# Two groups' Q ahead of K and V, column-piece casting loads, and x and raw weights in four gapped pieces of SBUF

### Which function is being tuned?

```python
x = L0_attn_x                                   # 16 x 2048 x 1024, f32
xn = layernorm(x)
q = elu(xn @ Wq.T) + 1;  k = elu(xn @ Wk.T) + 1;  v = xn @ Wv.T      # 16 heads of 64
kv = einsum('bhnd,bhne->bhde', k, v);  ks = k.sum(n)                 # sums over the whole sequence
att = einsum('bhnd,bhde->bhne', q, kv) / max(q . ks, 1e-6)
local = three-tap convolution of xn along the sequence, per channel, + conv_b
s = (att + local) @ Wp.T + bp
# fp4_linear(a, w): a and w are both rounded to FP4 in blocks of 16 (scale = max|block| / 6), then a @ w.T
h = silu(fp4_linear(xn, w_gate)) * fp4_linear(xn, w_up)              # 2816 channels
g = silu(fp4_linear(h, w_down))
out = x + s * g
```

### What was edited?

The units of Q of the groups 0 and 1 come first, then K and V of both. `wq`, `wk`, `wv` and `wp` are taken from plain transposed matrices by casting loads of GpSimd (f32 in HBM to bf16 in SBUF) of 256 or 512 columns, and these are issued at other places of the program. `X` and `W` get four pieces of 256 floats with a gap of 4 floats behind each, so that x, raw weights and the output move in packets of 1024 bytes. The times at which x of the next groups is normalized and turned are moved, and the transposes of the down weights stand at other places around the seam of the two stages.

```diff
     def unit(u):
 
...
         g_, l = u // UPG, u % UPG
-        if g_ in (0, NG - 1):
+        if u < 2 * UPG:
+
+            if u < 16:
+                return "q", u, 0, u // 8
+            return "kkvv"[u % 4], (u - 16) // 4, u % 2, (u - 16) // 16
+        if g_ == NG - 1:
 
             if l < 8:
-                return "q", l, 0
-            return "kkvv"[(l - 8) % 4], 4 * g_ + (l - 8) // 4, l % 2
+                return "q", 8 * g_ + l, 0, g_
+            return "kkvv"[(l - 8) % 4], 4 * g_ + (l - 8) // 4, l % 2, g_
         i, r = l // 6, l % 6
-        return ("q", 2 * i + r // 3, 0) if r % 3 == 0 else ("kv"[r % 3 - 1], 4 * g_ + i, r // 3)
+        return ("q", 8 * g_ + 2 * i + r // 3, 0, g_) if r % 3 == 0 else ("kv"[r % 3 - 1], 4 * g_ + i, r // 3, g_)
...
+
+    states_after = {last_of["v", i] + 2: i for i in range(NT - 1)}
+
+    sums_at, stats_at, norm_at, turn_at = {}, {}, {}, {}
+    for i in range(4, NT):
+        g_, k = i // 4, i % 4
+        if g_ == 1:
+            u0, at = 0, ((0, 1, 3, 4), (1, 4), (2, 3, 5, 6), (2, 3, 5, 6))
+        elif g_ == 2:
+            u0, at = UPG, ((0, 2, 11, 13), (3, 14), (9, 10, 16, 17), (10, 11, 17, 18))
+        else:
+            u0, at = (g_ - 1) * UPG, ((0, 2, 9, 11), (3, 12), (5, 6, 14, 15), (6, 7, 15, 16))
+        sums_at.setdefault(u0 + at[0][k], []).append(i)
+        norm_at.setdefault(u0 + at[2][k], []).append(i)
+        turn_at.setdefault(u0 + at[3][k], []).append(i)
+        if k % 2:
+            stats_at.setdefault(u0 + at[1][k // 2], []).append(i // 2)
...
-        X = sb("X", [P, 3, D])
+
+        X = sb("X", [P, 3, D // PIECE, PIECE + 4])
...
-        wq = sb1("wq", [P, KC, KC, P], BF16)
-        wk = sb1("wk", [P, 2, KC, 512], BF16)
-        wv = sb1("wv", [P, 2, KC, 512], BF16)
+        wq = sb1("wq", [P, KC, D], BF16)
+        wk = sb1("wk", [P, KC, D], BF16)
+        wv = sb1("wv", [P, KC, D], BF16)
...
-        W = sb1("W", [P, 3, D])
+        W = sb1("W", [P, 3, D // PIECE, PIECE + 4])
...
+        def pieces(buf, k, width=D):
+
+            return buf[:, k, 0:width // PIECE, 0:PIECE]
+
+        def cut(ap):
+
+            return ap.rearrange("p (a b) -> p a b", b=PIECE)
+
...
-                y.sig(e.dma_start(out=X[:, k % 3, :], in_=x_t[t]), s_x[k % 3])
+                y.sig(e.dma_start(out=pieces(X, k % 3), in_=cut(x_t[t])), s_x[k % 3])
...
-                y.sig(e.dma_start(out=W[:, t % 3, 0:sw], in_=wsrc[kind][c * P:(c + 1) * P, s0:s0 + sw]), s_w[t % 3])
+                y.sig(e.dma_start(out=pieces(W, t % 3, sw), in_=cut(wsrc[kind][c * P:(c + 1) * P, s0:s0 + sw])), s_w[t % 3])
...
+                for k in turn_at.get(u, []):
+                    turn_xn(k)
+                    if nload < NT + 2:
+                        load_x(nload)
+                        nload += 1
+                if g_ + 1 < NG and l == 20:
+                    store_xn(g_ + 1)
...
                 if g_ == NG - 1:
-                    if l in (10, 12, 14, 16):
-                        turn_wd(l - 10)
                     if l == 0:
                         y.wait_ge(s_halo, 2 * n_seq)
                         load_xhc(0)
                         load_xhc(1)
-                    if l % 3 == 2:
-                        q = l // 3
-                        store_loc(q)
-                        if q + 2 < CLEAD:
-                            load_xhc(q + 2)
+                    if l % 3 == 2 and l // 3 + 2 < CLEAD:
+                        load_xhc(l // 3 + 2)
+                    if l in (11, 14, 17, 20):
+                        turn_wd((l - 11) // 3 * 2)
+                    if l % 3 == 0 and l:
+                        store_loc(l // 3 - 1)
+            store_loc(CLEAD - 1)
...
+            for gk in (8, 10, 12):
+                turn_wd(gk)
             for j in range(NT + 1):
                 if j:
                     turn_h(j - 1, 2)
+                if j == 1:
+                    turn_wd(20)
...
-                    if j == 0:
-                        for gk in (8, 10, 12):
-                            turn_wd(gk)
...
+                    if j == 0:
+                        turn_wd(14)
...
                     if j == 0:
-                        for gk in range(14, DC, 2):
-                            turn_wd(gk)
+                        turn_wd(16)
...
+                    if j == 0:
+                        turn_wd(18)
...
-                job_max(v, n, W[:, n % 3, 0:sw], sw)
+                job_max(v, n, pieces(W, n % 3, sw), sw)
...
@@ -955,10 +1002,10 @@
                     if m >= 2:
...
-                if g_ + 1 < NG:
-                    i0 = 4 * (g_ + 1)
-                    if l in (0, 2, 9, 11):
-                        sums(i0 + (0, 2, 9, 11).index(l))
-                    if l in (5, 6, 14, 15):
-                        norm(i0 + (5, 6, 14, 15).index(l))
-                elif l % 3 == 1:
+                for k in sums_at.get(u, []):
+                    sums(k)
+                for k in norm_at.get(u, []):
+                    norm(k)
+                if g_ == NG - 1 and l % 3 == 1:
                     conv_products(a, l // 3)
...
+            def load_cols(dst, src, c0, w, s_done):
+
+                g.sig(e.dma_start(out=dst[:, :, c0:c0 + w], in_=src[:, c0:c0 + w].rearrange("(c p) d -> p c d", p=P)), s_done)
...
-            load_blocks(wq, wqT_d, 0, 2, s_wq[0])
+            load_cols(wq, wqT_d, 0, 256, s_wq[0])
...
             stats(0)
-            load_blocks(wq, wqT_d, 2, 4, s_wq[1])
+            load_cols(wq, wqT_d, 256, 256, s_wq[1])
             stats(1)
+            slot(1)
+
+            for k in range(2):
+                g.wait_ge(s_tx[k], 2)
             for k in (2, 3):
-                load_blocks(wq, wqT_d, 2 * k, 2 * k + 2, s_wq[k])
-            slot(1)
-            g.wait_ge(s_xn, 4)
-            for k in range(2):
-                load_blocks(wk, wkT_d, k, k + 1, s_wk[k])
+                load_cols(wq, wqT_d, 256 * k, 256, s_wq[k])
             slot(2)
             for k in range(2):
-                load_blocks(wv, wvT_d, k, k + 1, s_wv[k])
+                load_cols(wk, wkT_d, 512 * k, 512, s_wk[k])
             for n in range(3, LEAD):
                 slot(n)
             for u in range(NU):
                 g_, l = u // UPG, u % UPG
-                if g_ + 1 < NG and l in (3, 12):
-                    stats(2 * (g_ + 1) + (l == 12))
+                for k in stats_at.get(u, []):
+                    stats(k)
+                if u in (5, 6):
+                    load_cols(wv, wvT_d, 512 * (u - 5), 512, s_wv[u - 5])
...
-                        for k in range(4):
-                            load_rows(wp, wpT_d, k, s_wp)
+                        load_cols(wp, wpT_d, 0, 256, s_wp)
...
                     job_out(g, n, D)
+                    if j == 0:
+                        load_cols(wp, wpT_d, 256, 256, s_wp)
                     n = job_h(j, 2)
                     job_product(g, n, yv(n)[:, 0:SEGS[2][1]], SEGS[2][1])
+                    if j == 0:
+                        for k in (2, 3):
+                            load_cols(wp, wpT_d, 256 * k, 256, s_wp)
```

More of the change, by code:

```diff
@@ L32 @@
 UPG = 24
+PIECE = 256
 NQ = 3
@@ L84, in build_program @@
     x_d = nc.dram_tensor("x", [S_TOK, D], F32, kind="ExternalInput").ap()
-    wqT_d = nc.dram_tensor("wqT", [P, KC, KC, P], F32, kind="ExternalInput").ap()
-    wkT_d = nc.dram_tensor("wkT", [P, 2, KC, 512], F32, kind="ExternalInput").ap()
-    wvT_d = nc.dram_tensor("wvT", [P, 2, KC, 512], F32, kind="ExternalInput").ap()
+    wqT_d = nc.dram_tensor("wqT", [D, D], F32, kind="ExternalInput").ap()
+    wkT_d = nc.dram_tensor("wkT", [D, D], F32, kind="ExternalInput").ap()
+    wvT_d = nc.dram_tensor("wvT", [D, D], F32, kind="ExternalInput").ap()
     wpT_d = nc.dram_tensor("wpT", [D, D], F32, kind="ExternalInput").ap()
@@ L141, in unit @@
         g_, l = u // UPG, u % UPG
-        if g_ in (0, NG - 1):
+        if u < 2 * UPG:
[3 more added lines that the diff above has]
+        if g_ == NG - 1:
             if l < 8:
-                return "q", l, 0
-            return "kkvv"[(l - 8) % 4], 4 * g_ + (l - 8) // 4, l % 2
+                return "q", 8 * g_ + l, 0, g_
+            return "kkvv"[(l - 8) % 4], 4 * g_ + (l - 8) // 4, l % 2, g_
         i, r = l // 6, l % 6
-        return ("q", 2 * i + r // 3, 0) if r % 3 == 0 else ("kv"[r % 3 - 1], 4 * g_ + i, r // 3)
+        return ("q", 8 * g_ + 2 * i + r // 3, 0, g_) if r % 3 == 0 else ("kv"[r % 3 - 1], 4 * g_ + i, r // 3, g_)
     kq_before = [0] * (NU + 1)
     v_before = [0] * (NU + 1)
-    last_of = {}
+    first_of_group, last_of_group, last_of = {}, {}, {}
     for u in range(NU):
-        kind, i, h = unit(u)
+        kind, i, h, g_ = unit(u)
         kq_before[u + 1] = kq_before[u] + (kind != "v")
@@ L157, in build_program @@
         last_of[kind, i] = u
-    def states_after(u):
-        return [i for i in range(max(0, 4 * (u // UPG) - 1), 4 * (u // UPG) + 4) if last_of["v", i] + 2 == u]
+        last_of_group[g_] = u
```

(84 more changed lines are left out.)

### What did one profiled run look like?

One profiled execution on the slowest core, in us unless ns is written; L12 is line 12 of the kernel. 1 busy time (PEld: TensorE's weight loads), 2 busy tenths in 40 slices (PEclk: granted clock), 3 DMA queues, 4 the chain that ended last, 5 costly groups with the idle time before them and its releaser, 6 DMA issues.

```text
span 1656.5 us, 26465 instructions; the slowest of 8 cores (1643.8 to 1656.5 us)
## 1 busy us (share of the span) xinstructions
PE 1468.5 (89%) x7488; PEld 692.0 (42%) x7488; DVE 1158.2 (70%) x1852; ACT 733.1 (44%) x1210; POOL 999.5 (60%) x675
## 2 busy tenths in 40 slices
PE   0488888887887749999999999999999999999997
PEld 0133333333333314454445444544444444444443
DVE  1487877787883437777777777777777777777764
ACT  3266556666555414443444344434443444343221
POOL 3366656566665436676667666756775676666443
PEclk9899999999999979999999999999999999999999
DMA  9986686897884494455444544554455445544432
GB/s 173 230 224 187 194 212 177 214 217 182 212 209 96 92 166 102 95 105 120 88 95 107 119 88 95 109 117 89 94 111 115 91 94 110 114 92 91 89 75 53
DMA packets 400369, 217.02 MB, mean 131 GB/s; under 512 B 341344, under 2 KB 375136, under 8 KB 399712
## 3 DMA queue, kind: packets, MB, share of 16 engines
q1 hardware_dynamic: 388736, 198.55, 53.7%
q0 software_dynamic: 2272, 8.39, 3.6%
q10 hardware_dynamic: 9216, 8.39, 1.6%
HBM read 110.15 MB, written 47.97 MB: 95 GB/s over the span
## 4 chain that ended last, share of the span: by engine, by line
PE 62%; DVE 11%; issue 8%; DMA 6%; ACT 5%; POOL 4%; SPq 4%; ACTq 0%; DVEq 0%; POOLq 0%
PE psGU L714 36%; PE psD L690 18%; PE psGU L742 6%; DVE Y L358 4%; POOL O L384 3%; DVE Y L360 3%; DVE bscale L340 2%; SPq L450 2%; ACT expo L957 2%; DMA X<-x 2%; DMA xqf<-O 1%; ACT xqf L904 1%; PE psGU L768 1%; DMA qfm_d<-qst 1%; PE psGU L744 1%
## 5 line engine op out<-in xcount | busy, mean ns | idle before, releaser
L384 POOL TENSOR_TENSOR O<-Y,bscale 128x768 bf16<-128x768 f32 (+1 forms) x196 | 367.9, 1877 | 308.0 <-DVE Y L360 308.0
L376 ACT ACTIVATE psC<-Y 128x512 f32<-128x512 f32 (+1 forms) x392 | 218.5, 574 | 501.6 <-POOL Y L367 325.4
L367 POOL TENSOR_TENSOR Y<-Y,brs 128x1024 f32<-128x1024 f32 (+1 forms) x127 | 237.0, 1866 | 265.7 <-DVE brs L351 262.7
L714 PE MATMUL psGU<-wgT_q,xqf 128*128 128x512 bf16 (+1 forms) x1536 | 338.9, 364 | 28.3 <-DMA xqf<-O 18.7
L714 PE MATMUL psGU<-wuT_q,xqf 128*128 128x512 bf16 (+1 forms) x1536 | 336.1, 362 | 0.0
L690 PE MATMUL psD<-wdT_q,hqfm 128*128 128x512 bf16 x1408 | 326.1, 380 | 1.5 <-DMA hqfm<-O 1.5
L360 DVE SCALAR_TENSOR_TENSOR Y<-psC,Y 128x512 f32<-128x512 f32 (+1 forms) x392 | 260.5, 665 | 41.6 <-DVE Y L358 0.9
L358 DVE SCALAR_TENSOR_TENSOR Y<-psC,Y 128x512 f32<-128x512 f32 (+1 forms) x392 | 257.1, 656 | 43.5 <-ACT psC L376 39.5
L714 PEld LDWEIGHTS psGU<-wgT_q,xqf 128*128 128x128 bf16 x1536 | 149.4, 98 | 184.0 <-issue 32.9
L714 PEld LDWEIGHTS psGU<-wuT_q,xqf 128*128 128x128 bf16 x1536 | 150.6, 98 | 154.9 <-issue 1.7
L690 PEld LDWEIGHTS psD<-wdT_q,hqfm 128*128 128x128 bf16 x1408 | 135.4, 98 | 154.4 <-issue 3.5
(11 more groups left out here) (70 smaller groups left out, 1312.9 us busy)
## 6 DMA issues: line engine op xcount, KB each, us to landing
X<-x SPq DMA_DIRECT2D x63, 512.0 KB, 4.8
out<-X SPq DMA_DIRECT2D x32, 512.0 KB, 2.7
W<-wg SPq DMA_DIRECT2D x22, 512.0 KB, 5.0
W<-wu SPq DMA_DIRECT2D x22, 512.0 KB, 5.8
xhc<-xnfm_d SPq DMA_DIRECT2D x64, 128.5 KB, 2.7
W<-wd SPq DMA_DIRECT2D x16, 512.0 KB, 6.8
qfm_d<-qst ACTq DMA_DIRECT2D x64, 128.0 KB, 3.4
xnfm_d<-xnfm SPq DMA_DIRECT2D x8, 1024.0 KB, 6.3
```

What stands on the lines that cost most here:

```text
L367: g.sig(g.e.tensor_tensor(yv(n)[:, 0:width].rearrange("p (b k) -> p b k", k=16), src.rearrange("p (b k) -> p b k", k=16), brs[:, n % 2, 0: ...
L376: a.sig(a.e.activation(c[:, 0:w], yv(n)[:, lo:lo + w], AF.Abs, scale=SHIFT), s_abs)
L384: g.sig(g.e.tensor_tensor(O[:, n % 3, 0:width].rearrange("p (b k) -> p b k", k=16), yv(n)[:, 0:width].rearrange("p (b k) -> p b k", k=16), ...
L714: ins = e.matmul(psGU[:, 2 * pr + k, 0:cw], xqfm[j % 2][:, kc, :], w[:, kc, c0:c0 + cw], start=(kc == 0), stop=(kc == KC - 1))
```

### How fast was the old version?

| | us |
|---|---|
| time, median of 3 runs | 1660.42 (1657.24 to 1669.72) |
| the profiled execution: time | 1658.06 |
| the profiled execution: span of its slowest core (core 1) | 1656.5 |
| spans of the eight cores | 1643.8 to 1656.5 |
| busy: TensorE matmul / VectorE / GpSimd / ScalarE | 1468.5 / 1158.2 / 999.5 / 733.1 |
| TensorE's first wait, for the turned x (`xnfm`) | 51.9 |
| DMA: moved, and packets | 217.02 MB, 400369 |

### What did the forecast say?

TensorE was taken as the bound over the long middle, with gains only where it stands behind transposing DMAs at the start and the stage seam. Terms: 16 - 3 + 11 + 2 - 3 = 23 us, from 1660 to 1637 us, range 1618 to 1656.

### Did it help?

Slower: a run takes 1.1% more time than it did.

The changed kernel takes 1680.83 us (median of 4 runs, 1679.11 to 1683.48): it is slower. The ratio to the kernel before is 1.0112, with a 95% interval of 1.006 to 1.0164, or 19 us. Forecast were 1637 us and a gain of 23. (The ratios here are of undisturbed runs alone, so they can differ from a quotient of medians.)

What follows compares the result with a forecast made beforehand.

Steps and rivals of the forecast that it cites:

- Sixteen Q units give time for the rest; some of the gain, 3 us, is lost: Start of the first stage: Q units cover the later weight pieces; waits for these cost 3 us of the 16 gained.
- 16 - 3: Kernel start: first matmul at about 36 instead of 52 us gains 16 us, less 3 us of waits for later weights.
- The early start: Kernel start: with weight loads held back, transposes land by 35 us, first matmul at about 36 instead of 52: 16 us.
- Estimate 3 us lost: First stage: x and raw weights in four times as many packets, and longer GpSimd descriptor work before its statistics, lose 3 us.
- The way to the other side: First stage: small packets cost 10 to 15% more DMA time, raw weights fall behind, some 35 us longer, about 1672 us.
- 11 of these 13.8 us: Seam of the stages: down-weight transposes moved ahead of the loop and spread win 11 of 13.8 us of next-token transpose delay.
- 2 us: Last group, where TensorE has 22.07 of 30 us: reordering gives 2 us.
- The middle: 1000 to 1400 us: TensorE is busy throughout, DMA share only 0.49, so the change hardly touches it.

### Why was the prediction wrong?

It forecast 1637 us, 23 under before; the kernel takes 1680.83, a ratio of 1.0112 (1.006 to 1.0164). In what follows a group is 512 tokens, and a unit is eight matmuls of Q, K or V. The first gate matmul marks the end of the first stage, and the stretch from it to the first projection matmul is the seam. Waits and points of time are from profiled executions.

- **The main cause.** The changed order puts the Q units of two groups first. From its ninth unit on TensorE so wants x of the second group, and that isn't turned yet: it stands 39 to 44 us there, in every core. With the order alone put back (and with it the times at which x of the next groups is turned, and the places of V's weight loads) the kernel took 1661.9 us, a ratio of 1.0005 to the kernel before, and the first gate matmul came 19.9 us sooner.
- **The step that failed: "Sixteen Q units give time for the rest; some of the gain, 3 us, is lost".** Eight of these units need another group's x. Before, TensorE had 24 units to do until it wanted that x. The prediction asked when the weights come, and never when the activations of the moved units do. They hang on a chain of four x tiles in three buffers, statistics on GpSimd, and transposes that stand in SyncE's program behind raw weight loads and stores. With V's casting loads issued six units later the wait fell from 39 to 44 us to 25 to 30, so part of it came from these loads; what each link of the rest costs wasn't measured. The term was to be a gain of 13 us (16 - 3); the first gate matmul came 27.6 us late instead, and putting the order back took 19.9 us of that away.
- **The early start: the step was right, its worth wasn't.** Forecast was the first matmul at about 36 us instead of 52; it came at 31.4 instead of 50.0 (means of the cores). But in the first 110 us the DMA engines are full (a busy share of 0.89 to 0.95 before, 0.98 to 1.05 in the changed kernel), and each kernel that began early moved 19.1 to 23.4 MB in them on any core, the kernel before 22.2 to 23.7. With order and packets both put back, TensorE began 19.2 us early and reached the second stage 1.3 us late. It waited for V's weights instead, 13 to 18 us. A transfer that is held back so that another comes sooner is still to be made.
- **"Estimate 3 us lost" for x and raw weights in packets of 1024 bytes and for longer descriptor work on GpSimd: mis-sized.** With whole rows alone put back the first gate matmul came 10.3 us sooner; where the order was back already, whole rows brought 6.4 us. The ratio fell from 1.0112 to 1.0035. The changed kernel's DMA engines took 4.6% more time for each byte, and its loads of x and raw weights landed 0.3 to 0.5 us later in the mean of the cores. Most of it arises early: 6.8 of the 10.3 us are there by 267 us. On GpSimd the issue of a casting load took 0.87 to 1.06 us instead of 0.56 to 0.74, some 3 us in all over eight loads. The way to the other side that the prediction named, the same packets at 35 us, was so a minor one.
- **The casting loads in small pieces aren't to blame.** With the long ones of before put back, at the places of the changed kernel, it took 1705.11 us. Why it is slower with them isn't settled.
- **The seam, "11 of these 13.8 us" and "2 us": right in kind, too large here.** The forecast took 11 us from moving the transposes of the down weights out of the way of `xqf`, the turned x of the next tokens, and 2 us from reordering in the last group. From first gate to first projection matmul, the changed kernel won 3.7 us of 70.4. The wait for `xqf` went, but one of 7.7 to 9.7 us for the turned down weights (`wdT_q`) came. The prediction had counted with the slowest core, where the wait for `xqf` was 18.7 us; on the seven others it was 2.5 to 12.2 us. With only the seam's edit made to the kernel before, the stretch shrank by 7.8 us, no wait for `wdT_q` came on any core, and the ratio was 0.989 (0.9857 to 0.9922; in the timed runs the mean of the cores fell by 11 us and the slowest core by more). What takes 4 of these 7.8 us back in the changed kernel (the places of Wp's loads, or their packets) wasn't isolated; it isn't the order or the packets of x, since with both put back the wait for `wdT_q` was still 7.3 to 8.7 us.
- **The middle: right.** From first projection matmul to the end, 1026.6 us before and 1027.6 after.

The clock is a small part. After the stands of 11.31 and 44.23 us in the changed kernel eight matmuls of 512 columns took 3.57 us instead of 1.89, at the lower of the two levels of the granted clock (0.50 in 52.28 to 55.60 and in 109.00 to 112.60 us: 1.2 instead of 2.4 GHz); the unit behind them was slowed by at most 1.1 us. That is under 3 us for each stand. The mean granted clock of the cores fell from 0.976-0.984 to 0.962-0.968.

### What carries over to other kernels?

When units of work are moved forward, write down for each of their inputs, weights and activations alike, when it can be there, by the queue and the buffers that bring it. A start that is bound by DMA isn't made shorter by another order of the same bytes; look at what TensorE has done by the time the bytes are in, not at its first matmul: here it came 18.6 us sooner and the first stage ended 27.6 us later. And try the parts of a joint change by themselves: here the seam alone was 1.1% faster, under a change that was 1.1% slower.

### What did the runs show of the hardware?

- The issue of a transposing DMA took 1.2 to 1.3 us at its shortest. In the first 110 us, with casting loads in flight, single ones took 9.1, 11.9, 17.9 and 21.7 us; from 120 to 550 us, without these loads, none on the slowest core took over 4.3 us in any kernel. What stands behind it in SyncE's program was issued only after it (a load of x at 71.91 us, behind an issue of 9.08 us from 62.77 on).
- Casting loads in short packets (6.29 MB in 8320 packets by 110 us, where the kernel before has 6.29 MB in 1152) weren't worse for the other queues than long ones. With the long ones put back the changed kernel took 1705.11 instead of 1680.83 us, and x landed in 9.1 instead of 7.0 us (mean of the cores' medians, first 110 us), though transposes landed in 4.8 instead of 7.1.
- Packets of 1024 bytes instead of 4096 for x and raw weights went with 4.6% more DMA engine time for each byte in 100 to 540 us; with whole rows put back the time for each byte fell by 3.5%.
